# The prefix sum of a selective scan, moved to tokens on the partitions

## What was changed

The prefix is cut into three blocks of 512 tokens, and a block into 8 units of 128 tokens by 128 channels, 24 units in all, with the tokens of a unit on the partitions. For each unit four fp32 products multiply 32 rows of lag (32 channels by 128 tokens) by a block diagonal of a (32 by 512) and give the 2048 exponents of a token in four PSUM banks; each product stands in its own 32 rows of the array. ScalarE makes one exponential of 2048 elements from those four banks. u is transposed by TensorE, VectorE multiplies three or two of the four quarters of a unit by it and GpSimd the others. Four fp32 products with B as the 128 by 32 stationary operand, each in its own 32 columns of the array, sum over the tokens and add up in one PSUM bank over all 24 units. At the end VectorE transposes that bank in blocks of 32 and copies out the state. The three bf16 parts of B, the rows of B over the partitions in the prefix and the products with them on VectorE are gone. The four banks of the exponents have no second set: those of unit n wait for the exponential of unit n - 1. The diff, cut to its core:

```diff
-LEN = (T, 2 * T, T)
-N_PRE = len(LEN) - 1
+N_PRE = N_PRE_T // T
 SEG = N_PRE
-OFF = tuple(sum(LEN[:c]) for c in range(N_PRE + 1))
-PIECES = tuple(n // T for n in LEN)
...
+QP = 32
+NQ = P // QP
+UNITS = TT * NH
+N_UNITS = N_PRE * UNITS
+VEC_QUARTERS = (slice(0, 3), slice(2, 4))
+POOL_QUARTERS = (slice(3, 4), slice(0, 2))
+SIDE = slice(3 * QP, 6 * QP)
+N_RING = 4
+BEHIND = 2
...
+AT_CONV = ((0, 0, 1, 1, 2, 2, 3, 3), (0, 0, 1, 1, 2, 2, 3, 3), (1, 1, 2, 2, 3, 3, 4, 4))
+AT_Z = 0
+AT_KEEP_Z = 0
+AT_SILU = (3, 3, 4)
+AT_RB = (4, 4, 5)
+AT_KEEP_BC = (4, 4, 5)
+AT_TURN_BC = (5, 5, 6)
+AT_CLAMP = (4, 4, 5)
+AT_DT = (5, 5, 6)
+AT_SOFTPLUS = (5, 5, 6)
+AT_U = (6, 6, 6)
...
+        def unit_at(n):
+            two = weight[:, 2 * (n % N_RING):2 * (n % N_RING) + 2]
+            return two.rearrange("p n t -> p (n t)").rearrange("p (q s c) -> p q s c", q=NQ, s=NS)
...
+        r_bank = k_bank[0]
+        bc_bank = k_bank[1][:, 0:P]
+        bc_turned_bank = k_bank[1][:, P:2 * P].rearrange("p (t n) -> p t n", t=TT)
+        zero_column = k_bank[1][:, 2 * P:2 * P + 2]
+        sum_bank = kd_banks[:, 2]
+        u_bank = kd_banks[:, 3]
...
-            def row(c, s):
-                if s == 0:
-                    pe.wait_ge(bc_ready, c + 1)
-                if (c, s) == (0, 0):
-                    pe.wait_ge(pick_ready, 1)
-                if s >= N_BROW:
-                    row_read(c, s - N_BROW)
-                if (c, s) == (1, 0):
-                    pe.wait_ge(acc_done, sums(*last_vec(1, 0)))
-                if (c, s) == (1, 1):
-                    row_read(0, NS - 2)
-                    row_read(0, NS - 1)
-                for piece in range(PIECES[c]):
-                    last = mm(piece_of(row_bank(c, s), piece), pick_row[:, s:s + 1].broadcast_to([ROWS, P]),
-                              bc_parts[:, tokens(c, piece)], start=True, stop=True)
-                last.then_inc(b_rep, 1)
...
+            def turn_u_pair(pair):
+                c = 2 * pair // TT
+                pe.wait_ge(u_ready, c + 1)
+                if pair == 0:
+                    pe.wait_ge(fir[1], NTAP)
+                elif pair <= N_PRE * TT // 2:
+                    pe.wait_ge(v_weighted, pair * 2 * NH)
+                    pe.wait_ge(u_side_ready, pair)
+                else:
+                    pe.wait_ge(u_kept, pair - N_PRE * TT // 2)
+                for tile in (2 * pair, 2 * pair + 1):
+                    for half in range(NH):
+                        last = turn(turned_u(tile)[:, half * P:(half + 1) * P], u[:, half, tile * P:(tile + 1) * P],
+                                    ident)
+                last.then_inc(u_pair_turned, 1)
+            def exponents_of(n):
+                tile, half = divmod(n, NH)
+                if n % UNITS < NH:
+                    pe.wait_ge(lag_ready, n // UNITS * NH + half + 1)
+                if n == 0:
+                    pe.wait_ge(a_diag_ready, 1)
+                pe.wait_ge(w_ready, n)
+                for q in range(NQ):
+                    at = slice(q * QP, (q + 1) * QP)
+                    last = mm(row_banks[:, q], lag[at, half, tile * P:(tile + 1) * P],
+                              a_diag[at, half].rearrange("p s c -> p (s c)"), start=True, stop=True)
+                last.then_inc(exponents_done, 1)
+            def sum_up(n):
+                tile, half = divmod(n, NH)
+                if n == 0:
+                    pe.wait_ge(fir[1], NTAP)
+                pe.wait_ge(b_sides_ready, tile // TT + 1)
+                pe.wait_ge(v_weighted, n + 1)
+                pe.wait_ge(p_weighted, n + 1)
+                side = b_sides[:, tile].rearrange("p k n -> p (k n)")[:, (1 - half) * NS:(3 - half) * NS]
+                for q in range(NQ):
+                    last = mm(sum_bank[q * QP:(q + 1) * QP, :], side, unit_at(n)[:, q].rearrange("p s c -> p (s c)"),
+                              start=n == 0, stop=n == N_UNITS - 1, skip_group_check=True)
+                last.then_inc(summed_up, 1)
...
+            for n in range(N_UNITS + BEHIND):
+                c, j = divmod(n, UNITS)
+                if n < N_UNITS:
+                    exponents_of(n)
+                if n >= BEHIND: sum_up(n - BEHIND)
+                if n < N_UNITS and n % (2 * NH) == 0: turn_u_pair(n // (2 * NH))
+                if n >= N_UNITS: turn_own(n - N_UNITS)
+                if c < N_PRE:
+                    if c + 1 == SEG and j == AT_Z:
+                        z(0)
+                        z(1)
+                    for step in range(NH * NTAP):
+                        if AT_CONV[c][step] == j: conv(c + 1, step // NTAP, range(step % NTAP, step % NTAP + 1))
+                    if j == AT_RB[c]: r_and_bc(c + 1)
...
-            def weights(c, s):
-                if c == 0 and s >= N_WEIGHT:
-                    act.wait_ge(acc_done, sums(0, s - N_WEIGHT))
-                if c == 1 and s < N_WIDE:
-                    act.wait_ge(acc_done, sums(0, NS - N_WEIGHT + 2 * s + 1))
-                if c == 1 and s >= N_WIDE:
-                    act.wait_ge(acc_done, sums(1, s - N_WIDE))
-                for half in range(NH):
-                    if s == 0:
-                        act.wait_ge(lag_ready, c * NH + half + 1)
-                    fn(weight_at(c, s, half), lag[:, half, tokens(c)], ACT.Exp,
-                       scale=a_neg[:, half, s:s + 1]).then_inc(w_ready, 1)
+            def weights(n):
+                act.wait_ge(exponents_done, n + 1)
+                if n >= N_RING:
+                    act.wait_ge(summed_up, n - N_RING + 1)
+                two = weight[:, 2 * (n % N_RING):2 * (n % N_RING) + 2]
+                fn(two.rearrange("p n t -> p (n t)"), row_banks[:, :, :].rearrange("p b t -> p (b t)"),
+                   ACT.Exp).then_inc(w_ready, 1)
...
+            for n in range(N_UNITS):
+                weights(n)
+                c, j = divmod(n, UNITS)
+                if n == AT_ABS:
+                    act.wait_ge(wq, WQ_ABS - 1)
+                    fn(q_m[:, 0:WCOLS], q_n[:, 0:WCOLS], ACT.Abs, scale=MAGIC).then_inc(wq, 1)
+                if j == AT_SILU[c]:
+                    nc.scalar.preload_act_table_set("silu_and_others")
+                    silu_x(c + 1, 0)
+                    silu_x(c + 1, 1)
+                    if c + 1 == SEG: silu_of_z()
+                    exp_tables()
+                if j == AT_DT[c]: log_exp(c + 1)
...
-            def sum_half(c, s, half):
-                if is_vec(c, s):
-                    vec.wait_ge(w_ready, sums(c, s, half))
-                    vec.wait_ge(drive_done, drives(c, s, half if PIECES[c] == 2 else NH - 1))
-                    by = drive_wide if PIECES[c] == 2 else drive_banks[c][:, half]
-                else:
-                    vec.wait_ge(b_rep, c * NS + s + 1)
-                    vec.wait_ge(z_weighted, weighed(c, s, half if PIECES[c] == 2 else NH - 1))
-                    by = row_bank(c, s)
-                w = weight_at(c, s, half)
-                V.scalar_tensor_tensor(w, w, 1.0, by, ALU.mult, ALU.mult,
-                                       accum_out=acc[:, c, half, s:s + 1]).then_inc(acc_done, 1)
+            def keep_bc(c):
...
+            def keep_sides(c):
+                vec.wait_ge(bc_turned, c + 1)
+                if c == 0:
+                    vec.wait_ge(sides_zeroed, 1)
+                V.tensor_scalar(b_sides[:, c * TT:(c + 1) * TT, 1], bc_turned_bank[:, :, 0:NS], valid[:, c:c + 1], None,
+                                ALU.mult).then_inc(b_sides_ready, 1)
...
+            def keep_u_side(pair):
+                vec.wait_ge(u_pair_turned, pair + 1)
+                if pair >= 2:
+                    vec.wait_ge(p_weighted, (pair - 1) * 2 * NH)
+                V.tensor_copy(u_side[:, pair % 2],
+                              u_bank.rearrange("p (t d) -> p t d", t=2)[:, :, SIDE]).then_inc(u_side_ready, 1)
+            def weigh(n):
+                tile, half = divmod(n, NH)
+                q = VEC_QUARTERS[half]
+                vec.wait_ge(w_ready, n + 1)
+                w = unit_at(n)[:, q]
+                by = turned_u(tile)[:, half * P + q.start * QP:half * P + q.stop * QP]
+                by = by.rearrange("p (q c) -> p q c", c=QP).unsqueeze(2).broadcast_to([P, q.stop - q.start, NS, QP])
+                V.tensor_tensor(w, w, by, ALU.mult).then_inc(v_weighted, 1)
...
             def first_state():
-                vec.wait_ge(acc_done, NH * NS * N_PRE)
-                V.tensor_tensor(h0[:, :, :], acc[:, 0], acc[:, 1], ALU.add).then_inc(h0_step, 1)
+                vec.wait_ge(summed_up, N_UNITS)
+                V.transpose(sums[:, :], sum_bank).then_inc(h0_step, 1)
+                vec.wait_ge(h0_step, 1)
+                for half in range(NH):
+                    last = V.tensor_copy(h0[:, half], sums[:, half * NS:half * NS + (NS - 1) * (QP + 1) + 1:QP + 1])
...
-            def weigh_u(c, s):
-                pool.wait_ge(u_ready, c + 1)
-                if PIECES[c] == 1:
```

(210 more changed lines are left out.)

423 lines of the change are left out of this document (145 added, 278 removed).

## The program it belongs to

```python
D_MODEL, D_STATE, D_CONV, EXPAND = (128, 16, 4, 2)      # D_INNER = 256 channels, x is (2, 2048, 128)
xc = _silu(xc + conv_b[None, :, None]).transpose(0, 2, 1)
ssm = xc @ W_x
B_par = ssm[..., :D_STATE]
C_par = ssm[..., D_STATE:2 * D_STATE]
dt = jax.nn.softplus(ssm[..., -1:] + dt_bias[None, None, :])
A = -jnp.exp(A_log)
def step(h, inp):
    xt, dtt, Bt, Ct = inp
    dA = jnp.exp(dtt[:, :, None] * A[None])
    h = h * dA + (dtt * xt)[:, :, None] * Bt[:, None, :]
    y = jnp.einsum('bds,bs->bd', h, Ct)
    return (h, y)
```

## Where the time went without the edit

| | before |
|---|---|
| device time, median of 3 | 197.49 us (197.22 to 197.82) |
| device time of the profiled execution | 198.63 us |
| its span, slowest core | 196.5 us (193.1 to 196.5 over the cores) |
| busy: TensorE, VectorE | 146.4 us (74%), 170.7 us (87%) |
| busy: ScalarE, GpSimd | 136.4 us (69%), 153.4 us (78%) |

### One profiled run, no edit

The page is one execution under the profiler, slowest core; times in us unless marked ns, Lnnn a source line. Parts: engine busy times, 40 slices in busy tenths (PEclk is TensorE's granted clock), DMA queues, the critical chain, the costliest instruction groups (busy, mean ns, idle before and its releaser), DMA issues.

```text
span 196.5 us, 1973 instructions; the slowest of 8 cores (193.1 to 196.5 us)
## 1 busy us (share of the span) xinstructions
PE 146.4 (74%) x502; PEld 67.4 (34%) x504; DVE 170.7 (87%) x300; ACT 136.4 (69%) x214; POOL 153.4 (78%) x127
## 2 busy tenths in 40 slices
PE   7979988697232569976224358599999999898991
PEld 2523333231000033412000035265566664644571
DVE  0197988959999898999999899999999997698963
ACT  2118599798997845899979644599999991045341
POOL 2192659999799999986999994779999996292354
PEclk9999999969855557999855555869999999999999
DMA  5970000000000000000040000122443340000001
GB/s 104 231 265 0 0 0 3 2 2 0 0 0 0 2 0 0 0 2 0 0 163 4 0 0 0 38 72 85 101 98 95 106 108 0 0 0 2 3 0 53
DMA packets 4891, 7.56 MB, mean 38 GB/s; under 512 B 512, under 2 KB 2048, under 8 KB 4880
## 3 DMA queue, kind: packets, MB, share of 16 engines
q1 hardware_dynamic: 4592, 7.16, 13.0%
q10 hardware_dynamic: 288, 0.27, 0.7%
HBM read 7.14 MB, written 0.29 MB: 38 GB/s over the span
## 4 chain that ended last, share of the span: by engine, by line
PE 41%; POOL 17%; DVE 15%; ACT 12%; issue 9%; DMA 4%; POOLq 0%; ACTq 0%; DVEq 0%
PE kd_banks L710 14%; POOL weight L1405 11%; ACT weight L898 5%; POOL weight L1400 4%; DMA packed<-in_pack 4%; PE row_banks L675 4%; PE kd_banks L482 3%; PE kd_banks L675 3%; PE kd_banks L503 3%; DVE weight L1171 3%; PE row_banks L575 2%; PE kd_banks L551 2%; DVE kd_banks L1157 2%; PE kd_banks L703 2%; DVE dt L1117 1%
## 5 line engine op out<-in xcount | busy, mean ns | idle before, releaser
L898 ACT ACTIVATE weight<-lag,a_neg 128x512 f32<-128x512 f32 (+1 forms) x64 | 54.6, 924 | 8.6 <-DVE weight L1171 6.8
L1405 POOL TENSOR_TENSOR weight<-weight,u 128x1024 f32<-128x1024 f32 x22 | 51.0, 2362 | 2.4 <-ACT weight L898 2.4
L1171 DVE SCALAR_TENSOR_TENSOR weight<-weight,row_banks 128x512 f32<-128x512 f32 (+1 forms) x54 | 46.2, 900 | 1.8 <-POOL weight L1405 1.2
L575 PE MATMUL row_banks<-bc_parts,pick_row 96*128 96x512 bf16 x48 | 20.7, 507 | 31.5 <-DVE weight L1171 30.3
L1413 POOL TENSOR_TENSOR dt<-lag,xc 128x512 f32<-128x512 f32 x31 | 38.9, 1286 | 6.4 <-DVE lag L1206 6.4
L710 PE MATMUL kd_banks<-dt,packed 128*128 128x512 f32 x64 | 30.5, 608 | 0.0
L1400 POOL TENSOR_TENSOR weight<-weight,u 128x1024 f32<-128x1024 f32 x9 | 21.1, 2364 | 2.1 <-ACT weight L898 2.1
L575 PEld LDWEIGHTS row_banks<-bc_parts,pick_row 96*128 96x128 bf16 x48 | 3.6, 105 | 53.5 <-DVE weight L1171 43.0
L1206 DVE TENSOR_TENSOR_SCAN lag<-weight,h,kd_banks 128x512 f32<-128x512 f32 x18 | 21.9, 1256 | 0.0
L953 ACT ACTIVATE weight<-dt,a_neg 128x512 f32<-128x512 f32 x32 | 21.0, 711 | 0.0
L974 ACT ACTIVATE u_scaled<-u_tokens,b_tokens 128x256 f32<-128x256 f32 x46 | 19.6, 496 | 0.0
(11 more groups left out here) (162 smaller groups left out, 262.4 us busy)
## 6 DMA issues: line engine op xcount, KB each, us to landing
xc<-c_stage SPq DMA_DIRECT2D x16, 256.0 KB, 3.3
gate<-in_w_ffn SPq DMA_DIRECT2D x1, 560.0 KB, 9.4
taps_bc<-in_taps SPq DMA_DIRECT2D x2, 256.0 KB, 7.9
pre_t<-in_x_pre SPq DMA_DIRECT2D x1, 512.0 KB, 10.3
pre_t<-in_x_pre SPq DMA_DIRECT2D x1, 257.5 KB, 4.1
seg_t<-in_x_seg SPq DMA_DIRECT2D x1, 257.5 KB, 7.7
x_res<-in_x_rows SPq DMA_DIRECT2D x1, 256.0 KB, 7.1
out<-out_rows SPq DMA_DIRECT2D x4, 64.0 KB, 1.5
```

What stands on the lines that cost most here:

```text
L575: last = mm(piece_of(row_bank(c, s), piece), pick_row[:, s:s + 1].broadcast_to([ROWS, P]), bc_parts[:, tokens(c, piece)], start=True, stop ...
L898: fn(weight_at(c, s, half), lag[:, half, tokens(c)], ACT.Exp, scale=a_neg[:, half, s:s + 1]).then_inc(w_ready, 1)
L1171: V.scalar_tensor_tensor(w, w, 1.0, by, ALU.mult, ALU.mult, accum_out=acc[:, c, half, s:s + 1]).then_inc(acc_done, 1)
L1405: G.tensor_tensor(w, w, u[:, half, tokens(c)], ALU.mult).then_inc(z_weighted, 1)
```

## Expected

Bound: a ring of TensorE's exponents and ScalarE's exponential in turn. From first exponential to first scan 48 + 21 + 17 + 3 + 5 = 94 us against 97.7, about 4 us less: 193.5 us, range 187 to 209.

## On the chip

Slower: a run takes 2.2% more time than it did.

The changed kernel takes 201.80 us (median of 4 runs, 201.64 to 202.16) against 197.38 us for the kernel before: a ratio of 1.0223 (95% interval 1.0201 to 1.0245), so 4.4 us slower. In its profiled execution (201.64 us, span 199.5 us) TensorE alone has more to do: VectorE fell from 170.7 to 135.5 us, GpSimd from 153.4 to 125.7, ScalarE from 136.4 to 124.0, while TensorE rose from 146.4 to 175.5.

The account below looks back on a forecast made before the run.

Parts of the forecast that it names:

- the price of an fp32 product: Exponent products on TensorE: four fp32 products of 128x512 in the whole array take 1.88 us, about 0.43 us apart.
- 2.1 us: Exponent products of a unit on TensorE: the time of all four if they run one behind the other.
- the sum of the forecast: First exponential to first scan: 48 + 21 + 17 + 3 + 5 = 94 us, against 97.7 us before.
- The gap of the ring: TensorE's exponents and ScalarE's exponential in turn on four banks: ScalarE waits 1.0 us for four fp32 products.
- 17 open gaps: Between the 24 units' exponentials: about 17 of the 24 gaps are open, at 1.0 us each, 17 us.
- 3 us of other waits: In the ring: 3 us for lists worked in order, such as GpSimd's quantising and the lag at a block's start.
- The 24 exponentials: ScalarE in the ring: an exponential of 2048 takes about 2.0 us, so 24 units take 48 us.
- ScalarE's other work: ScalarE from first exponential to first scan, apart from the exponentials: 75.40 less 54.6, about 21 us.
- the row tiles would run side by side: A unit's four exponent products on TensorE overlap: 0.19 + 0.6 + some 0.2 for staggered starts, 1.0 us.
- The rival told beside the forecast: In the ring: fp32 products don't overlap or TensorE's clock falls, gap 2.1 us or more, about 212 us; slower 0.37.
- the 5 predicted: Behind the last exponential: GpSimd's product, the sum and the transpose take about 5 us before the first scan.
- The base: Kernel before, first exponential at 24.1 us to first scan at 121.8 us: 97.7 us to set against the new prefix.

## Afterwards

### Why the prediction was wrong

Forecast were 193.5 us (187 to 209) and most likely a gain; the kernel takes 201.8 us, 4.4 us more than before. The time lies in the range, its sign was missed.

**The main cause.** The change puts TensorE in turn with ScalarE, and the convolution of the next block, one fp32 product of 128x512 for each tap, stands in the same TensorE list. A unit (one of the 24 pieces of 128 tokens by 128 channels) that also holds two taps takes 3.98 us (exponents 1.07, sum 1.00, two taps 1.92), of which ScalarE works 1.88. Leaving out 18 of the 24 convolution products, and nothing else, gave 193.9 us: 7.9 us less, more than the whole loss of 4.4 us. In the chain of waits behind the first exponential these products stand for 18.8 us; in the kernel before it was 6.9 us, and 11 of their 48 records lay ahead of the first exponential. There TensorE had room: its products that spread the rows of B had 30.3 us of idle time behind VectorE. But TensorE was in that chain too, and no run left the products out of the kernel before, so what they cost there stays open.

**The step that failed: the price of an fp32 product.** The prediction read four records of 128x512 in 1.88 us, in the trace of the kernel before, as four products, 0.43 us each. They are two products of 0.86 us, two records each, as the counts of the changed kernel show: 24 units of four exponent products are 192 records. The same misreading hid in the "2.1 us" for four products one behind the other, which measured 3.69 us in a kernel whose four exponent products all read the same rows. Beside that price stood the omission that mattered: the sum of the forecast had a term for TensorE's exponent products, but none for the rest of TensorE's list. At 0.43 us a tap the four products that sum over the tokens and two taps would have passed under the exponential (1.0 + 0.86 against 1.88 us), and leaving this work out of the sum would have done no harm; at 0.86 us they don't (1.0 + 1.92). With the 18 products left out ScalarE's idle time from the first exponential to the last fell from 28.8 to 22.3 us, near the 20 of the forecast.

**The gap of the ring.** The forecast had ScalarE wait 1.0 us for the exponent products in 17 open gaps, plus 3 us of other waits, together 20 us. The number was right (ScalarE waited for TensorE before 17 of the 23 exponentials behind the first), the size wasn't: 1.26 to 1.40 us where TensorE had no taps between, mostly 2.10 to 2.51 us where it had them or the products for z, 28.8 us in all (93.20 less 64.38). That the 1.0 us came near was partly luck, as it was added up for four records and the products have eight (1.14 us). With the exponential made in two halves, so that the banks become two sets, and all the work kept, the turn went from 1.26 to 0.37 us in the units free of other waits, and the whole kernel to 200.4 us; so the single set costs about 1.4 us while the taps are there, which is close to the spread of the runs (199.6 to 202.4). With the 18 products left out as well it took 190.3 us, 3.6 us less than with the single set.

**What came out as predicted or better.** The 24 exponentials took 45.0 us for 48, and ScalarE's other work 19.4 us for 21. That the row tiles would run side by side was right: eight records in 1.14 us, for 3.69 us in the same rows. The rival told beside the forecast, products that don't overlap or a fallen clock and a gap of 2.1 us or more, did not come about: the clock stood at 1.00 from 24.4 us to the first scan. So the kernel became slower by another way than the one named, and the range held the time by luck: it ended at 209 us, below the 212 us of its own rival, and terms that were too large hid part of those that were too small.

**Head, tail and base.** The head kept its length (the first exponential starts at 24.4 us for 24.1). From the last exponential to the first scan it took 6.5 us for the 5 predicted; GpSimd makes u of the core's own tokens (2.36 us) ahead of its share of the last unit (2.35 us) there. So from the first exponential to the first scan the sum of 94 us became 99.7 (45.0 + 19.4 + 28.8 + 6.5). The base was too high as well: 97.7 us is that stretch on the slowest core of one execution, while core 2 of the same execution took 96.3 us. Against it the new 99.7 us are 3.4 us more. From the first scan to the end it took 75.4 us for 74.7 (slowest core) and 74.3 (core 2). GpSimd waited 2.8 us there for the rows of C, which it did not in the kernel before; whether the difference comes from that, and what made those loads late, was not tried.

### What to carry to other kernels

When a change moves an engine into a chain of turns, add up that engine's whole list between two turns, not only the new instruction: work that stood partly in idle time now has a full price. Check the price of an instruction against its count in the source before using it, as one fp32 product can be two records. And work taken off two full engines gains nothing by itself: here VectorE and GpSimd lost 35 and 28 us of busy time and the kernel got slower, because the time of a unit went to the third engine.

### What the runs showed of the hardware

- Four fp32 products of 32 rows and 512 columns in four different row groups took 1.14 us, in one row group 3.69 us; four of 32 columns in four column groups took 1.06 us (no run put those in one column group).
- Two exponentials of 1024 out of four PSUM banks took 1.94 us and one of 2048 took 1.88 us, so halving it costs only 0.06 us. In the kernel before, one of 1024 took 1.14 us; it read from SBUF and took its scale from a column, and which of the two makes the difference was not tried.
- With the exponent products one behind the other TensorE was busy for 38.99 of 40 us, and yet the granted clock was 0.70 on average over that stretch: some units ran at 2.4 GHz (3.69 us for eight records), others at 1.2 GHz (7.19 us). With the same products side by side it stayed at 1.00, that is 2.4 GHz. In the kernel before the clock was at 0.50 from 100 to 120 us, where TensorE was busy for 8.87 of 20 us and waited 10.4 us for VectorE. Why it falls under a busy TensorE was not tried.
